# Decoder layer on one core: x2 and attention weights of later batches turned through DRAM and VectorE, with a new order of x1 turns and of the passage between phases

## The edit

For batches 1 to 3, PE no longer turns att and x2. SP stores each 128-row tile in four DMAs in block order (128-byte runs), waits until they have landed, and loads it back with one DMA into a new buffer `tb`; DVE turns the 32x32 blocks in place, ACT and DVE make the high and low halves from `tb`. SP handles the tiles of one batch one after the other. The x1 turns move one or more stages earlier, and the energies of tiles 2 and 3 from the stage after inner tile 6 to that after tile 5. The loads of the context and x1 of batch i+2 are issued behind the att round trips of batch i+1. In the passage, the att turns of tiles 2 and 3, nine matmuls of output tile 2 (into bank 5) and the 12 matmuls of the first cross-attention product come before the wait for the last group's `ot`.

```diff
+            tb = s2("tb", [P, K, N])
-            X_STAGES = [[], [("ctx_turn",)], [("ctx",)], [("qk",)], [("en", 0, 1), ("soft", 0, 1), ("x1_turn", 0)],
-                        [("x1_turn", 1), ("x1t", 0)], [("en", 2, 3), ("soft", 2, 3), ("x1_turn", 2), ("x1t", 1)],
-                        [("at", 0, 1), ("x1_turn", 3), ("x1t", 2)], [("at", 2, 3), ("x1t", 3)],
-                        [("xm", 0)], [("xm", 1)], [("xm", 2), ("xm", 3)], [("x2t", 0, 1)], [("x2t", 2, 3)], [], []]
+            X_STAGES = [[], [("ctx_turn",)], [("ctx",)], [("qk",), ("x1_turn", 0)],
+                        [("en", 0, 1), ("soft", 0, 1), ("x1_turn", 1), ("x1t", 0)],
+                        [("en", 2, 3), ("soft", 2, 3), ("x1_turn", 2), ("x1t", 1)], [("x1_turn", 3), ("x1t", 2)],
+                        [("x1t", 3), ("at_turn", 0), ("at_turn", 1), ("at", 0, 1)], [("at_turn", 2), ("at_turn", 3), ("at", 2, 3)],
+                        [("xm", 0)], [("xm", 1)], [("xm", 2), ("xm", 3)], [("x2_turn", 0), ("x2_turn", 1), ("x2t", 0, 1)],
+                        [("x2_turn", 2), ("x2_turn", 3), ("x2t", 2, 3)], [], []]
...
+                def turn_by_dma(b, t, src, rows, cols, stored, loaded, first=0):
+                    for r in range(J):
+                        sp.dma_start(rows[t, r], src[r * HD:(r + 1) * HD, t, :].rearrange("s (c e) -> s c e", e=HD)
+                                     ).then_inc(stored[t], 16)
+                    sp.wait_ge(stored[t], first + 16 * J * b)
+                    sp.dma_start(tb[:, :, t * P:(t + 1) * P], cols[t]).then_inc(loaded[t], 16)
+
+                def turn_att(b):
+                    if b > 1:
+                        sp.wait_ge(x2t_done, C * b)
+                    for m in range(C):
+                        sp.wait_ge(att_done, b * C + m + 1)
+                        turn_by_dma(b, m, att, att_rows, att_cols, att_stored, att_loaded, 16)
+
+                def turn_x2(b, t):
+                    if t == 0:
+                        sp.wait_ge(at_done, C * b)
+                    sp.wait_ge(x2_ready, b * C + t + 1)
+                    turn_by_dma(b, t, x2n, x2_rows, x2_cols, x2_stored, x2_loaded)
...
                     for i in range(B):
+                        if i + 1 < B:
+                            turn_att(i + 1)
                         if i + 2 < B:
                             load_ctx(i + 2)
                             load_x1_blocks(i + 2)
+                        if i + 1 < B:
+                            for t in range(C):
+                                turn_x2(i + 1, t)
+                        if i + 2 < B:
                             load_x1(i + 2)
                         for t in range(C):
                             store(i, t)
...
+# DVE
+                    elif st[0] == "at_turn":
+                        m = st[1]
+                        cols = slice(m * P, (m + 1) * P)
+                        dve.wait_ge(att_loaded[m], 16 * b)
+                        nc.vector.transpose(tb[:, :, cols], tb[:, :, cols]).then_inc(at_turned, 1)
+                    elif st[0] == "at" and not first_x(b):
+                        for m in st[1:]:
+                            cols = slice(m * P, (m + 1) * P)
+                            dve.wait_ge(xhi_done, xhi(b, AT + m))
+                            nc.vector.tensor_tensor(att_lo[:, :, cols], tb[:, :, cols], f32v(att_hi[:, :, cols]), ALU.subtract
+                                                    ).then_inc(at_done, 1)
...
+# PE
                         if t == 0:
-                            pe.wait_ge(xp_done, xp_read(b, AT + C - 1))
-                            if not first_x(b):
+                            if first_x(b):
+                                pe.wait_ge(xp_done, xp_read(b, AT + C - 1))
+                            else:
+                                pe.wait_ge(at_done, C * b)
                                 pe.wait_ge(x1t_done, K * b)
...
                     if f == 0:
-                        pe.wait_ge(xp_done, xp_read(i, X2T + C - 1))
+                        pe.wait_ge(x2t_done, C * i + C)
...
# last_batch
-                    ("X", "at", 0, 1), ("turned_back", b, g), ("ot_hi", b, g), ("ot_lo", b, g), ("X", "at", 2, 3), ("prep", b, 6),
-                    ("out", b, 0), ("X", "squares", 0), ("stats", b, 0), ("prep", b, 7), ("X", "xm", 0), ("prep", b, 8),
+                    ("X", "at", 0, 1), ("X", "at", 2, 3), ("out_part", b, 2), ("X", "xm_ps", 0),
+                    ("turned_back", b, g), ("ot_hi", b, g), ("ot_lo", b, g), ("prep", b, 6),
+                    ("out", b, 0), ("X", "squares", 0), ("X", "xm_x2", 0), ("stats", b, 0), ("prep", b, 7), ("prep", b, 8),
```

More of the change, by code:

```diff
@@ L65 @@
 XP_FIRST = 24
-XP_LATER = 18
+XP_LATER = 10
 PREP = 9
@@ L79, in build @@
     x1_dram = nc.dram_tensor("x1_scratch", (B * C, P, D), F32, kind="Internal").ap()
+    att_dram = nc.dram_tensor("att_scratch", (C, K, J, HD, J, HD), F32, kind="Internal").ap()
+    att_rows = att_dram.rearrange("t k q s r e -> t r s (k q) e")
+    att_cols = att_dram.rearrange("t k q s r e -> t (q s) k (r e)")
+    x2_dram = nc.dram_tensor("x2_scratch", (C, K, J, HD, J, HD), F32, kind="Internal").ap()
+    x2_rows = x2_dram.rearrange("t k q s r e -> t r s (k q) e")
+    x2_cols = x2_dram.rearrange("t k q s r e -> t (q s) k (r e)")
     ctx_t = ctx_in.rearrange("b (t p) d -> b p t d", p=P)
@@ L240, in b5_free, with out_bank @@
                 return B5_USES * b + n + 1
+            def out_bank(b, c):
+                return 5 if isinstance(b, int) and b == B - 1 and c == 2 else 6 + c % 2
             def b5_read(b, n):
@@ L403, in build @@
             x1b_loaded = [sem(f"x1b{k}_loaded") for k in range(K)]
+            att_stored = [sem(f"att{t}_stored") for t in range(C)]
+            att_loaded = [sem(f"att{t}_loaded") for t in range(C)]
+            at_turned, at_done = sem("at_turned"), sem("at_done")
+            x2_stored = [sem(f"x2{t}_stored") for t in range(C)]
+            x2_loaded = [sem(f"x2{t}_loaded") for t in range(C)]
+            x2t_turned, x2t_done = sem("x2t_turned"), sem("x2t_done")
             ct_turned, ct_done = sem("ct_turned"), sem("ct_done")
@@ L442, in build @@
                      + [AT + m for m in range(C)] + [X2T + t for t in range(C)])
-            HIGHS_LATER = ([CT + k for k in range(KC)] + [QK, QK + 1, x1t_use(0), x1t_use(1), AT, AT + 1, x1t_use(2),
-                                                          AT + 2, AT + 3, x1t_use(3)] + [X2T + t for t in range(C)])
+            HIGHS_LATER = ([CT + k for k in range(KC)] + [QK, QK + 1]
+                           + [x1t_use(0), x1t_use(1), x1t_use(2), x1t_use(3), AT, AT + 1, AT + 2, AT + 3] + [X2T + t for t in range(C)])
             EN0 = KC + 2
@@ L449, in first_x @@
                 return isinstance(b, int) and b == 0
-            TURNS = [CT + k for k in range(KC)] + [x1t_use(t) for t in range(C)]
+            TURNS = [CT + k for k in range(KC)] + [x1t_use(t) for t in range(C)] + [AT + m for m in range(C)] + [X2T + t for t in range(C)]
             LATER = [n for n in range(XP_FIRST) if n not in TURNS]
@@ L621, in x_stage @@
                         nc.gpsimd.tensor_tensor(dst, w, w, ALU.mult).then_inc(sq_pool, 1)
-                    elif st[0] == "xm":
+                    elif st[0] in ("xm", "xm_x2"):
                         rstd_op(mv2, ve2, rstd2, st[1], mv2_ready, ve2_ready, rstd2_ready, b * C + st[1] + 1)
@@ L701, in x_stage @@
                             act.wait_ge(nmax_ready, b * C + m + 1)
+                            if not first_x(b):
+                                act.wait_ge(att_stored[m], 16 + 16 * J * (b - 1))
                             nc.scalar.activation(att[:, m, :], xp(b, en_use(m))[:], ACT.Exp, scale=-1.0,
@@ L709, in x_stage @@
                                                  ).then_inc(att_done, 1)
+                    elif st[0] == "at" and not first_x(b):
+                        for m in st[1:]:
+                            cols = slice(m * P, (m + 1) * P)
+                            act.wait_ge(at_turned, C * (b - 1) + m + 1)
+                            nc.scalar.activation(att_hi[:, :, cols], tb[:, :, cols], ACT.Copy).then_inc(xhi_done, 1)
                     elif st[0] == "at":
@@ L712, in x_stage @@
                             high(b, AT + m, att_hi[:, :, m * P:(m + 1) * P], blocks(b, AT + m), func=ACT.Copy)
+                    elif st[0] == "x2t" and not first_x(b):
+                        act.wait_ge(u_ps, FT * b)
+                        for t in st[1:]:
+                            cols = slice(t * P, (t + 1) * P)
+                            act.wait_ge(x2t_turned, C * (b - 1) + t + 1)
+                            nc.scalar.activation(x2t_hi[:, :, cols], tb[:, :, cols], ACT.Copy, scale=X2_SCALE
+                                                 ).then_inc(xhi_done, 1)
                     elif st[0] == "x2t":
@@ L818, in x_stage @@
```

(39 more changed lines are left out.)

## The program it belongs to

```python
# B = 4 batches, N = D = 512, context width 256, feed-forward width 1536; all float32
x = layernorm(x + lightning_attention(x))                  # phase 1, its result is x1
query = ctx @ Wq.T + bq
key   = ctx @ Wk.T + bk
att   = softmax(query @ key.T, axis=-1)                    # 512 x 512 per batch
x = layernorm(x + einsum('bln,bmn->blm', x, att))          # its result is x2
gate = silu((x @ q(gate_w)) * gate_scale)                  # q: rounding to fp8
up   = (x @ q(up_w)) * up_scale
x = layernorm(x + ((gate * up) @ q(down_w)) * down_scale)
```

## Where the time went without the edit

| what | value |
|---|---|
| median of 3 executions | 641.08 us (640.85 to 641.62) |
| profiled execution, own time | 640.95 us |
| its span | 639.2 us, granted TensorE clock 0.99 |
| PE busy | 617.8 us, 97% |
| DVE busy | 431.7 us, 68% |
| POOL busy | 331.1 us, 52% |
| ACT busy | 220.8 us, 35% |
| chain that ended last | PE 89%, DVE 5%, ACT 3% |
| DMA | 41.33 MB, mean 65 GB/s |

### One profiled run, no edit

How to read it: one execution, slowest core, us unless ns; L and a number is a source line. 1 busy time by engine, 2 the same in 40 slices (tenths; PEclk the granted TensorE clock), 3 DMA queues, 4 the chain that set the end, 5 groups by cost and what they waited for, 6 DMA issues and landing times.

```text
span 639.2 us, 11916 instructions
## 1 busy us (share of the span) xinstructions
PE 617.8 (97%) x4449; PEld 392.6 (61%) x4449; DVE 431.7 (68%) x764; ACT 220.8 (35%) x438; POOL 331.1 (52%) x337
## 2 busy tenths in 40 slices
PE   5999999999999999997999899999999999999996
PEld 4776787768767786665845465455654555544444
DVE  4767866886778767798887854568454775445424
ACT  6334321343034303375434611157111472113310
POOL 4179674868486966748752232442324532335333
PEclk9999999999999999997899999999999999999999
DMA  6603313321224033441261050120511000000001
GB/s 213 182 18 101 99 34 106 108 82 49 98 61 136 33 99 84 127 106 34 69 153 27 14 103 17 49 50 0 99 33 43 22 0 0 1 33 34 0 1 66
DMA packets 65247, 41.33 MB, mean 65 GB/s; under 512 B 46272, under 2 KB 49088, under 8 KB 65216
## 3 DMA queue, kind: packets, MB, share of 16 engines
q1 hardware_dynamic: 64016, 40.40, 22.6%
q10 hardware_dynamic: 1200, 0.53, 0.3%
HBM read 32.53 MB, written 8.39 MB: 64 GB/s over the span
## 4 chain that ended last, share of the span: by engine, by line
PE 89%; DVE 5%; ACT 3%; DMA 1%; issue 1%; POOL 1%; SPq 0%; POOLq 0%; DVEq 0%; ACTq 0%
PE bank L845 25%; PE bank L1390 13%; PE bank L859 13%; PE bank L760 10%; PE bank L1401 7%; PE bank L1486 6%; PE bank L1350 3%; PE bank L1426 2%; PE bank L1355 2%; PE bank L775 2%; PE bank L1410 1%; DMA xy<-in_x_dram 1%; PE bank L1371 1%; PE bank L1436 1%; PE bank L1453 1%; DVE ot_lo L1633 1%
## 5 line engine op out<-in xcount | busy, mean ns | idle before, releaser
L845 PE MATMUL bank<-x2t_hi,wgu 128*128 128x512 f16 x384 | 145.7, 379 | 0.0
L845 PE MATMUL bank<-x2t_lo,wgu 128*128 128x512 f16 x384 | 145.5, 379 | 0.0
L636 POOL TENSOR_TENSOR fu_lo<-fu,fu_hi 128x512 f16<-128x512 f32 x48 | 56.3, 1173 | 123.8 <-ACT fu_hi L720 123.6
L726 ACT ACTIVATE th<-bank,tanh_scale 128x512 f32<-128x512 f32 x48 | 32.9, 686 | 121.4 <-PE bank L845 121.4
L859 PE MATMUL bank<-wdn,fu_hi 128*128 128x512 bf16 (+1 forms) x204 | 73.5, 367 | 0.0
L859 PE MATMUL bank<-wdn,fu_lo 128*128 128x512 bf16 (+1 forms) x204 | 73.5, 366 | 0.0
L1228 POOL TENSOR_TENSOR rs<-ss_e,neg_half 128x16 f32<-128x16 f32 x16 | 48.5, 3034 | 40.5 <-DVE ss_e L1624 40.5
L845 PEld LDWEIGHTS bank<-x2t_hi,wgu 128*128 128x128 f16 x384 | 37.5, 98 | 47.1 <-issue 4.4
L845 PEld LDWEIGHTS bank<-x2t_lo,wgu 128*128 128x128 f16 x384 | 37.6, 98 | 42.8
L1205 POOL TENSOR_TENSOR raw<-raw,magic 128x512 f32<-128x512 f32 x36 | 50.7, 1409 | 13.8 <-DVE magic L1567 13.8
L1013 DVE SCALAR_TENSOR_TENSOR tu<-th,bank 128x512 f32<-128x512 f32 x48 | 32.8, 683 | 26.5 <-ACT th L726 26.5
(11 more groups left out here) (211 smaller groups left out, 1421.8 us busy)
## 6 DMA issues: line engine op xcount, KB each, us to landing
xy<-in_x_dram SPq DMA_DIRECT2D x32, 256.0 KB, 4.2
x_scratch<-xy SPq DMA_DIRECT2D x16, 256.0 KB, 2.7
x1n<-x_scratch SPq DMA_DIRECT2D x16, 256.0 KB, 2.9
out_dram<-y SPq DMA_DIRECT2D x16, 256.0 KB, 2.0
raw<-in_L_ffn_gate_w_dram SPq DMA_DIRECT2D x12, 256.0 KB, 2.8
raw<-in_L_ffn_up_w_dram SPq DMA_DIRECT2D x12, 256.0 KB, 2.8
raw<-in_L_ffn_down_w_dram SPq DMA_DIRECT2D x12, 256.0 KB, 2.6
x1b<-x_scratch SPq DMA_DIRECT2D x48, 64.0 KB, 2.5
```

What stands on the lines that cost most here:

```text
L636: nc.gpsimd.tensor_tensor(fu_lo[:, f, :], fu[:, f % 2, :], fu_hi[:, f, :], ALU.subtract).then_inc(flo_done, 1)
L726: nc.scalar.activation(th[:, f % 2, :], bank[f % 2][:], ACT.Tanh, scale=tanh_scale[:, f:f + 1]).then_inc(th_done, 1)
L845: mm = nc.tensor.matmul(bank[first_bank + f % 2][:], wgu[:, w, k, f * P:(f + 1) * P], xt[:, k, :], start=(k + q == 0), stop=(k == K - 1 an ...
```

## Expected

The prediction took PE to bound phase 2 and summed 641.1 - 16.8 (turns and waits) - 2.5 (passage) + 19 (PE standing) + 6 (clock) = 646.8 us. It said 646, range 631 to 656.

## On the chip

Change in run time: +1.9%.

| what | before | after |
|---|---|---|
| median | 641.13 us (640.85 to 642.64, 5 runs) | 653.65 us (652.44 to 655.4, 5 runs) |
| ratio, 95% interval | | 1.0194 (1.0176 to 1.0212) |
| profiled execution, own time | 640.95 us | 655.4 us |
| its span | 639.2 us | 653.7 us |
| granted TensorE clock | 0.99 | 0.975 |

A forecast was written before the change was run, and what follows sets the result against it.

The forecast's parts named there:

- PE bounds phase 2, so removed turns are gained: Phase 2: matmul follows matmul nearly without idle time; twelve pairs of turns at 1.2 us go, a gain of 14.6 us.
- The waits of 2.2 us in batch 1 go: Earlier x1 turns remove a PE wait of 1.7 us at 364.97 and some 0.5 us before it.
- A tile's round trip takes 4.6 us, serially: Att tiles through DRAM: 1.6 us for issues before the last store, 2.5 to land, 0.5 to issue the load.
- PE stands about 19 us in all: Ahead of the first cross product: PE idle about 7 us in batch 1 and 6 in each other later batch.
- Three stalls lose 6 us of clock: After PE's stalls in batches 1 to 3: lower granted clock, 2.3 us lost after one idle stretch, about 6 for three.
- The passage fills the 4.4 us gap, keeps the clock and gains 2.5 us: Passage between the phases: fills PE's 4.4 us gap, keeps the clock; only 2.5 us counted, as DVE is busy behind it.
- The x2 trips just fit behind the down tiles: Phase 2: x2's trips through DRAM hide in the four down tiles, about 21 us, and were expected just to fit.
- stores that might land sooner than reads: DRAM round trips: stores landing sooner than reads would take some time back, lowering the sum of 646.8 to 646 us.
- The other way that the prediction named: Att trips of some 3.5 us a tile: stalls about 3 us each, little clock loss, about 631 us; faster at all: 0.31.

## Review

### Why the direction was right and the size too small

The main cause of the slower time is the att half of the change. Its tiles come back from DRAM after PE needs them: PE stands 5.9, 6.0 and 6.7 us ahead of the first cross product of the three later batches. With att turned by PE again and all else as changed, the kernel took 634.65 us instead of 653.65. The att half costs 19 us, the rest of the change gains some 6.5. The mechanism was forecast: PE is relieved, then stands for the trips and loses clock. What failed is the size of several terms, first of all the gain.

Point by point:

- **PE bounds phase 2, so removed turns are gained.** Right in kind. The size failed: the prediction took 1.2 us for a pair of turns and 14.6 us for twelve. That pair was the slowest of the twelve; in the kernel before they took 1.17, 1.09, 0.88 and 0.87 us in the first later batch and 0.87 or 0.88 in the others, 11.0 us in all. The product was off as well, as twelve times 1.17 is 14.0. This step overstated the gain by 3.6 us, the largest error.
- **The waits of 2.2 us in batch 1 go.** They did, but the new order put 1.3 us of small waits ahead of two inner tiles of that stretch. With att turned by PE again PE still waited 1.7 us in that batch, ahead of a pair of turns.
- **A tile's round trip takes 4.6 us, serially.** From the first store to the end of the load's issue the twelve took 3.8 to 5.3 us, 4.4 on average. With the stores of the next tile issued before the last ones had landed, the kernel fell by 11.7 us at the same bytes and the same work. Stores of 64 KB landed after 2.6 us (att) and 2.1 us (x2) by the medians, and four of them took 1.9 to 2.4 us to issue. For DMAs that GpSimd issues, the Trainium skill ("DMA: Bandwidth & Descriptors", Anatomy of one DMA) puts most of a fixed cost of about 2 us on the receipt of the last write. The trace agrees in size, though SyncE issued these; no run here shows the receipt by itself.
- **PE stands about 19 us in all.** Measured 18.6 us ahead of the cross products (5.9 us where 7 was forecast, 6.0 and 6.7 where 6 was) and the 1.3 us of small waits besides. What the prediction did not see is that the trips are only the first of two limits. With the trips overlapped DVE worked nearly without a gap through the last 6.7 us, waited for no DMA, and PE still stood 2.6 us in two of the batches and 4.3 in the third. That limit is read from the trace; no run took work off DVE.
- **Three stalls lose 6 us of clock.** The prediction's own figure, 2.3 us a stall, makes 6.9. The loss was 7.8: the 12 matmuls behind each wait took 5.2 or 5.3 us, not 2.9 (7.0 us in three batches), and the next 16 took 0.4 more in two of them (0.8). With the wait filled by matmuls of no use the kernel fell by 7.0 us and the 12 matmuls took 2.9 again, at granted clock 1.00 in place of 0.50. These are the two levels, 2.4 and 1.2 GHz. The Trainium skill ("TensorE: Matmul & The Clock Gate", What's actually happening) names them for a busy and an idle array. The trace agrees: 0.50 behind the idle time, 1.00 where it was filled.
- **The passage fills the 4.4 us gap, keeps the clock and gains 2.5 us.** From the trace before to the trace after it gained 0.8. The gap is filled, but PE then waits 1.4, 2.3 and 0.8 us, 4.5 in all, for x2n and the squares, which DVE and GpSimd deliver no sooner. Nor was the clock kept: from 311.3 to 316 us it was 0.50, in the kernel before 0.96. With the old passage put back into the changed kernel, the time did rise by 2.5 us, but there the old order took 1.2 us longer than in the kernel before, with 0.7 us more of waiting for the squares and the clock lower behind it. Why the clock differs stays open.
- **The x2 trips just fit behind the down tiles.** They did, and with room: DVE's last x2 half ended 3.6 to 4.0 us ahead of the first inner tile of the next batch.

With the measured sizes the sum closes: 641.1 - 11.0 - 2.2 - 0.8 + 19.9 + 7.8 = 654.8, against 655.4 for the execution that was traced and 653.65 as the median. The forecast of 646 missed because the terms of the gain were too large by 5.3 us (19.3 forecast, 14.0 measured) and those of the loss too small by 2.7 (25 forecast, 27.7 measured). The net is the difference of two sums much larger than itself, so these errors more than doubled it. Another 0.8 us was taken off for stores that might land sooner than reads; the att stores landed no sooner, 2.6 against 2.5 us.

The other way that the prediction named, trips of 3.5 us a tile and 631 us, did not come about: no trip was that short. What was lacking was time between att and its first use. With the four cross products one inner tile later the kernel with its serial trips took 638.18 us, and with overlapped trips too 630.44 us, 1.8% faster than the kernel before.

### What to carry to other kernels

When work is moved off the bounding engine, count the time from its last input to its first use, and set against it every serial step, DMA landings and the in-order queue of the engine that finishes the job. Do it before counting what is saved. A wait of some 6 us on TensorE cost more than its length here, 2.3 to 2.8 us of lower clock behind it. The cheapest cure was more independent work ahead of the first use (15.5 us less), then to issue the next store before the last has landed (11.7 us less by itself).

### What the runs showed of the hardware

- Idle time of 1.0 to 2.6 us ahead of the cross product cost no clock in five cases (2.9 us for the next 12 matmuls), and in one case of 2.61 us it cost 1.5 us (4.36 us for them). In all seven cases with 4.3 to 6.8 us of idle time the 12 took 5.17 to 5.29 us, some 2.3 us more.
- A turn of a 128x128 float32 block on PE is listed with 272 ns, yet eight of them hold the engine only 0.87 us: they overlap and follow each other every 0.11 us.
- Stores to DRAM in runs of 128 bytes landed about as soon as reads in such runs: 2.1 us (x2) and 2.6 us (att) against 2.4 us for 64 KB, medians of 48 each in the changed kernel.
